# A state-space stage whose xc gate moves from VectorE to GpSimd, in two operations

## What was changed

VectorE's one operation (tanh + 1) * conv_sum becomes two of GpSimd: tanh * conv_sum, written over the tanh, and that plus conv_sum, written to xc. The place of the gate, 19, stays, behind the tap addition of the same place and ahead of the step. The second operation waits for the first by a semaphore. VectorE waits for all gates of a quarter before the quarter's first step.

```diff
                     pl.sem_inc(hc_ok, 4)
+                    pl.sem_inc(xs, 2)
...
+                    def gate_x(q, u):
+                        U = JD * q + u
+                        pl.wait_ge(x_th, U + 1)
+                        pl.tensor_tensor(th[:, 0, :], th[:, 0, :], acc[:, u % 2, :], ALU.mult).then_inc(xg, 1)
+                        pl.wait_ge(xg, U + 1)
+                        pl.tensor_tensor(xc[:, q % 2, u, :], th[:, 0, :], acc[:, u % 2, :], ALU.add).then_inc(xs, 1)
+
                     def slot(q, T):
                         for k in range(TAPS):
                             for u in units(T, ADD[k], UNIT):
                                 add_tap(q, u, k)
+                        for u in units(T, GATE_X, UNIT):
+                            gate_x(q, u)
...
-                    for s, v in ((xs, 2), (zg, 2), (part_ok, 1), (sc, NA), (yo, 2)):
+                    for s, v in ((zg, 2), (part_ok, 1), (sc, NA), (yo, 2)):
...
-                    def gate_x(q, u, part):
-                        dve.wait_ge(x_th, JD * q + u + 1)
-                        dve.scalar_tensor_tensor(xc[:, q % 2, u, :], th[:, 0, :], 1.0, acc[:, u % 2, :],
-                                                 ALU.add, ALU.mult).then_inc(xs, 1)
...
-                        for what, first, every, parts in ((gate_z, GATE_Z, UNIT, 1), (gate_x, GATE_X, UNIT, 1), (log_rest, D0 + 6, DUNIT, 2)):
+                        for what, first, every, parts in ((gate_z, GATE_Z, UNIT, 1), (log_rest, D0 + 6, DUNIT, 2)):
...
                             dve.wait_ge(dl_ok, 2 * q + 2)
+                            dve.wait_ge(xs, 2 + JD * (q + 1))
```

More of the change, by code:

```diff
@@ L800, in build @@
             z_th, x_th = sem("tanh_z_done"), sem("tanh_x_done")
-            zg, xs = sem("gate_done"), sem("xc_done")
+            zg, xs, xg = sem("gate_done"), sem("xc_done"), sem("tanh_acc_done")
             bc_mm, bc_cp = sem("x_dbl_done"), sem("x_dbl_copied")
```

## The program it belongs to

```
xe, z  = split(layernorm(x) @ W_in)          # 1024 channels each
xc     = silu(causal_conv4(xe) + conv_b)     # the gate of the change
dbl    = xc @ W_x                            # 64 columns for delta, 16 for B, 16 for C
delta  = softplus(dbl[:, :64] @ W_dt + b_dt)
h[t]   = exp(delta * A) * h[t-1] + delta * B * xc    # for each channel and state
y      = sum_n(h * C) + xc * D
x      = x + (y * silu(z)) @ W_out
```

## The kernel as it stood

| what | value |
|---|---|
| median of 3 runs (lowest to highest) | 1870.55 us (1869.83 to 1871.69) |
| profiled execution: its own time, its span | 1870.39 us, 1868.6 us |
| busy, whole span: PE, DVE, ACT, POOL | 1661.0, 1358.1, 1097.4, 543.4 us |
| slots alone, 737 to 806 us (69 us): PE, DVE, ACT, POOL busy | 47.34, 18.54, 41.96, 17.57 us |
| slots and steps, 806 to 945 us (139 us): the same | 115.86, 133.39, 97.76, 109.57 us |
| steps alone, 1217 to 1350 us (133 us): the same | 110.77, 130.12, 74.98, 98.22 us |

### Profiler output for the unedited kernel

The page is one execution under the profiler, slowest core; times in us unless marked ns, Lnnn a source line. Parts: engine busy times, 40 slices in busy tenths (PEclk is TensorE's granted clock), DMA queues, the critical chain, the costliest instruction groups (busy, mean ns, idle before and its releaser), DMA issues. The chain is left out here.

```text
span 1868.6 us, 27022 instructions
## 1 busy us (share of the span) xinstructions
PE 1661.0 (89%) x7698; PEld 1271.1 (68%) x7698; DVE 1358.1 (73%) x2349; ACT 1097.4 (59%) x2009; POOL 543.4 (29%) x705
## 2 busy tenths in 40 slices
PE   6899999999999996778889789778863999999995
PEld 5488888888888874555467457445352888888884
DVE  4255555555565553289999999999953999999994
ACT  3644444444444433676666666665523788888884
POOL 0200000000000001368778778767713011111111
PEclk9999999999999997889989989989966999999998
DMA  5000001000002003421211201200075166445112
GB/s 208 29 29 29 29 28 56 28 28 28 28 28 90 0 1 84 147 69 57 91 35 57 91 24 46 91 1 1 1 252 172 54 226 204 164 162 168 28 28 62
DMA packets 87568, 138.01 MB, mean 74 GB/s; under 512 B 11040, under 2 KB 43952, under 8 KB 87456
## 3 DMA queue, kind: packets, MB, share of 16 engines
q1 hardware_dynamic: 81840, 123.73, 19.4%
q0 software_dynamic: 5648, 13.37, 3.4%
HBM read 225.22 MB, written 20.92 MB: 132 GB/s over the span
## 5 line engine op out<-in xcount | busy, mean ns | idle before, releaser
L927 POOL TENSOR_TENSOR state_C<-state,BC_rows 128x256 f32<-128x256 f32 x512 | 388.9, 760 | 151.5 <-DVE state L1225 138.6
L1010 PE MATMUL bankY<-state_C,ident 128*128 128x256 f32 x1024 | 338.9, 422 | 77.9 <-POOL state_C L927 75.8
L1225 DVE TENSOR_TENSOR_SCAN state<-dA,bank_dx 128x256 f32<-128x256 f32 x512 | 346.5, 677 | 15.8 <-issue 7.8
L1010 PEld LDWEIGHTS bankY<-state_C,ident 128*128 128x128 f32 x1024 | 177.1, 196 | 213.9 <-POOL state_C L927 192.1
L1114 ACT ACTIVATE dA<-delta,channel_params 128x252 f32<-128x252 f32 x512 | 248.0, 500 | 96.5 <-DVE state L1225 94.7
L661 DVE TENSOR_REDUCE neg_max<-bankS 128x1 f32<-128x512 f32 x128 | 88.3, 691 | 214.2 <-PE bankS L526 208.8
L1190 DVE TENSOR_TENSOR bank_dx<-bank_dx,BC_rows 128x256 f32<-128x256 f32 x512 | 211.3, 413 | 1.1
L262 PE MATMUL bankJ<-Wv_HL,ctxT_HL 128*128 128x512 f32 x768 | 193.3, 401 | 1.5 <-DVE ctxT_HL L275 1.5
L262 PE MATMUL bankJ<-ctxT_HL,Wk_HL 128*128 128x512 f32 x768 | 192.2, 399 | 0.0
L856 POOL DMA_DIRECT2D channel_params<-in_L_attn_A_log x1 | 0.9, 916 | 630.6 <-POOLq L491 630.6
L287 ACT ACTIVATE K_stacked<-bankJ,bk 64x512 fp32r<-64x512 f32 x128 | 87.4, 682 | 132.3 <-PE bankJ L262 130.6
(11 more groups left out here) (226 smaller groups left out, 2755.3 us busy)
## 6 DMA issues: line engine op xcount, KB each, us to landing
Ve<-in_L_ffn_V SPq DMA_DIRECT2D x25, 2048.0 KB
We<-in_L_ffn_W SPq DMA_DIRECT2D x25, 2048.0 KB
Woe<-in_L_ffn_W_out SPq DMA_DIRECT2D x25, 2048.0 KB
ctx_rows<-in_ctx SPq DMA_DIRECT2D x16, 1024.0 KB, 5.4
Win<-in_L_attn_W_in SPq DMA_DIRECT2D x64, 256.0 KB, 2.9
BC_rows<-bc_scratch SPq DMA_DIRECT2D x16, 1024.0 KB, 10.3
slot_rows_scratch<-zeros SPq DMA_DIRECT2D x23, 258.0 KB, 6.4
slot_rows<-slot_rows_scratch SPq DMA_DIRECT2D x23, 256.0 KB, 2.6
```

The lines of the kernel that those rows point to most:

```text
L927: pl.tensor_tensor(hc[:, n % 4, :], hs[:, n % 4, :], BC[:, q % 2, 1, n, :], ALU.mult).then_inc(hc_ok, 1)
L1010: pe.matmul(bankY[j % 2][:, 0:QT], ident[:, :], hc[:, n % 4, :], start=False, stop=(n == N - 1)).then_inc(y_mm, 1)
L1225: dve.tensor_tensor_scan(hs[:, n % 4, :], dA[:, i % NA, :], bx[i % NX], 0.0, ALU.mult, ALU.add).then_inc(sc, 1)
```

## Timing with the edit

Run time went up by 0.91%.

The change made the kernel slower: 1888.44 us (1887.82 to 1888.69, 3 runs) against 1870.55 us, a ratio of 1.0091 with a 95% interval of 1.0071 to 1.0111. The profiled execution has a span of 1886.9 us, 18.3 us more than before.

What follows compares the result with a forecast made beforehand. The prediction took GpSimd to become the limit in both stretches: 1870.5 us plus 16 us for three mixed quarters and 10 us for the first quarter gave 1896.5 us. It predicted 1896 us, 8 times in 10 between 1885 and 1906 us.

Steps and rivals of the forecast that it cites:

- 16 us from three mixed quarters: Where slots and steps mix: 5.4 us lost a quarter after VectorE's lead makes good some 2 us, 16 us in all.
- 10 us from the first one: First quarter, slots alone: seven units at 1.3 us more are 9 us, plus a last gate ending 1.1 us later.
- GpSimd becomes the limit where slots and steps mix: Mixed quarters: GpSimd needs about 9.7 us a unit with the gate, against VectorE's pace of 8.79 us.
- Each operation of GpSimd costs its 726 to 749 ns: Mixed quarters: products at 749 ns, additions at 726 ns; the gate adds 1.45 us and some 0.1 us of wait.
- 58 places: Mixed quarter, first gate to last: GpSimd's 71.1 us of products, additions and gates against VectorE's 63.7 us.
- the 2 us that VectorE's lead of four steps was to make good: Mixed quarters: some 2 us of each 7.4 us go into the four-step lead and return after the last gate.
- VectorE's saved 0.4 us is worthless: Mixed quarters: VectorE's 0.4 us saved a gate gains nothing, because its scan may lead by four steps only.
- The first quarter loses by a loop: First quarter: tanh to addition 0.88, additions 2.47, gate about 1.6, handover 0.1, about 5.0 us a unit against 3.74 us.
- 1.1 us at the end: First quarter: the last gate on GpSimd ends 1.1 us later than VectorE's 0.43 us operation did.
- Both losses add: Whole kernel: the mixed quarters' 16 us and the first quarter's 10 us were summed onto 1870.5 us.
- The total of 1896 us: Whole kernel: 1870.5 + 16 + 10 = 1896.5 us, predicted as 1896 us; slower by over 0.2% at chance 0.95.
- 7.4 us a quarter: Mixed quarters: GpSimd's 71.1 us over VectorE's 63.7 us between first and last gate, before the lead's 2 us return.

## Looking back

### Why the direction came out, and why the size and the split are off

The main cause of the slowdown is GpSimd's own time. With VectorE's gate left as it was and two operations of the gate's shape added to GpSimd, whose results nobody uses, the kernel took 1890.97 us beside 1871.83 us: 19.1 us slower, where the change took 1888.44 us beside 1870.55 us and was 17.9 us slower. So most of the loss does not come from xc being made on another engine: only in the first quarter, which lost 5.8 us there and 8.6 us with the change, are 2.8 us not reproduced. The match of the totals is closer than that of the parts, as the mixed quarters lost 13.3 us there and 7.8 us with the change (3). The change's 7.8 us are GpSimd's pace: 9.13 us a unit for 8.79 us, over seven units from the first gate to the last, is 2.4 us a quarter.

The prediction was 1896 us, 16 us from three mixed quarters and 10 us from the first one.

1. *GpSimd becomes the limit where slots and steps mix.* Right. Its idle time fell to 1.7 us in a stretch of 69 us, and a unit takes 9.13 us on GpSimd and on VectorE alike (8.79 us before). That it is a limit crossed and not a cost for each operation is shown by one added operation: GpSimd then had twelve in a unit, about 8.3 us, and the three mixed quarters took 431.2 us, against 430.1 us before and 437.9 us with the change. Each added operation at its share would have made 434.0 us.
2. *Each operation of GpSimd costs its 726 to 749 ns, a unit 9.7 us, so the mixed quarters lose 16 us.* This is the step that failed; they lost 7.8 us. Those are lengths of records, and records of operations in a row overlap: the next starts 0.685 us after the last, and thirteen and the gate's inner wait are 9.0 us; with delays by VectorE's dx 9.13 us were measured. The 749 ns also hold such delays: beside VectorE's gate of xc a product took 0.82 us, beside dx up to 0.92 us. The profile before had a sign of the overlap: between 820 and 900 us GpSimd's lengths (56.2 and 16.7 us) and its idle 9.8 us add up to 82.7 us in 80 us. With 0.685 us the same sum over 58 places gives 39.7 + 14.4 + 12.0 = 66.1 us against 63.7 us, a loss of 2.4 us a quarter; measured were 3.2, 2.5 and 2.1 us. The gates stand at places 19 to 75, which are 56 apart and not 58; with 56 the loss is 64.7 - 61.5 = 3.2 us. Either way little or nothing is left for the 2 us that VectorE's lead of four steps was to make good.
3. *VectorE's saved 0.4 us is worthless.* Wrong, though not by VectorE's time. With the gate kept on VectorE beside the two unused GpSimd operations, the mixed quarters lost 13.3 us, 5.5 us more than with the change. That gate reads two tiles of SBUF. It took 579 ns beside a GpSimd at work without rest (399 ns before), and a GpSimd operation beside it took about 0.91 us in place of 0.73 us. A unit took 9.30 us for 9.13 us, an estimated 4 us over 24 gates. Taking the gate off VectorE spared GpSimd these delays. Another 0.8 us of the 5.5 us lie in the first 16 steps, where TensorE's granted clock stayed low longer, and the rest is open.
4. *The first quarter loses by a loop, 5.0 us a unit for 3.74 us, and 1.1 us at the end: 10 us.* Right in mechanism. The loop is 4.69 us, shorter by the same error: the gate lengthens GpSimd's part of it by 1.3 us (3.77 us for 2.47 us), not 1.6 us. With the tanh moved behind the next tap product the 0.93 us of waiting in it went away and the loop was 3.90 us.
5. *What the first quarter's sum left out.* Up to the start of x_dbl the quarter took 45.76 us for 35.25 us, 10.5 us more. Of these 1.8 us come from VectorE, which has no gate to wait for and halves W_out just while GpSimd adds the last taps (3.37 us for two additions, 1.59 us once W_out had to wait for the last gate). Then 1.9 us were given back (28.35 us for 30.27 us from x_dbl to the first dx). In that stretch TensorE's granted clock rose to 2.4 GHz while the sixteen matmuls of x_dbl ran and stayed there for 6.83 us in place of 3.41 us; else it was at 1.2 GHz. It fell while pairs of small matmuls ran with waits of 0.93 us between them. Three such pairs took 0.70 us, where before one did; at the lower clock a pair took 1.22 us. In all eight profiles this stretch took 28.2 to 28.8 us at a mean clock of 0.62 or 0.63 of full, and 30.0 to 30.7 us at 0.56. The kernel with the first quarter's gates back on VectorE was among the quick ones (28.2 us), so these 1.9 us are not shown to belong to the change. The net loss is 8.6 us.
6. *Both losses add.* With the first quarter's gates back on VectorE the kernel took 1877.62 us (1871.83 before it), with only those on GpSimd 1880.26 us (1872.76 before it). The stretches on their own account for 7.5 us (mixed quarters) and 8.9 us (first quarter), 16.4 us as with the change. The whole times, 5.8 and 7.5 us over the kernel before, add up to 13.3 and not 17.9 us, mostly because the stage started at different times.
7. *The total of 1896 us.* It lies 7.6 us above the 1888.44 us measured. The mixed quarters were taken 8 us too dear and the first quarter 1.4 us, while 2.0 us of a gap ahead of the stage, which is not explained by the change, went the other way. The time lies 3.4 us inside the lower end of the range, 1885 us, and that is partly luck: 2.0 us of this gap and 1.8 us of W_out stood nowhere in the sum, and 1.9 us came back by the clock.

### What to carry to other kernels

Before moving work to an engine that looks idle, sum its work in the stretch where it would act, by the distance between starts of operations in a row and not by the length of one record. Here that was 0.685 us against 0.73 to 0.75 us, and it made 7.4 us a quarter of what is 2.4 us by the same sum. The first operation added fitted under VectorE's pace nearly free and the second did not, and an operation put into a loop of three engines lengthens each turn, though GpSimd was busy for only 17.57 of the first quarter's 65.52 us. An operation with two SBUF inputs costs the neighbour too: VectorE and GpSimd are to be looked at as a pair.

### What the runs showed of the hardware

- A VectorE operation with two SBUF inputs that starts inside a GpSimd operation took the longer the more of that one was left: with the change, VectorE's dx took 0.70 us when it started 0.32 us into a GpSimd record of 0.73 us, and 0.63 us when it started 0.39 us into one. It took 0.41 us where GpSimd was at rest, and there GpSimd's next product took 0.82 us; in the first two cases it took 0.91 to 0.92 us.
- VectorE's two operations on W_out (128x2048, SBUF to SBUF) and GpSimd's additions hold each other up: 3.05 us for 2.36 us, and 3.37 us for 1.59 us. The Trainium skill's page "SBUF — State Buffer", section "Who interferes with whom", says that a tensor_scalar of VectorE in a two-port mode and GpSimd's work exclude each other for a whole instruction. These numbers agree in kind; which mode VectorE was in no profile here shows.
- The stage started 0.7 to 0.8 us after the 2 MB load of W_out had landed in all eight profiles, and that load took 10.7 us in the profile before, 12.7 us in the one of the change and 10.9 to 13.9 us in the others. The gap between the last operation of the norm and the stage's first one went with it. ScalarE's first row of the stage shows it, for the kernel before and the change:

```profile
740.73 1.28 ACT L1026 ACT_TABLE_LOAD   x1 [7.37 <-PEq L133]
```

```profile
742.97 1.28 ACT L1036 ACT_TABLE_LOAD   x1 [9.38 <-PEq L133]
```

The kernel with the first quarter's gates on VectorE has 24 of the change's 32 gates on GpSimd and a gap of 7.81 us, nearly the short one. What makes the load take longer, and so whether these 2 us belong to the change, stays open; it was not tried apart.
